# Last two groups multiplied by halves of their rows, and the last block ended in halves (graph layer, Trainium2)

## The diff under test

The last block's stream stops TensorE's usual products after 14 of 16 groups, and ScalarE copies that sum out of PSUM. The last two groups are multiplied in two passes: first the rows 0 to 255 of both groups, then the rows 256 to 511, each pass in a PSUM bank of its own, with 24 matmuls of 256 columns. VectorE adds each pass to the copied sum (`sum_half`). The second product of the first half stands inside the second pass of TensorE, after 3 of its 8 chunks. Everything behind runs by halves of two tiles; in VectorE's order the second sum stands ahead of the first inversion. In each half ScalarE normalises one tile and VectorE the other, and each half has its own store. Mean and variance come from `bn_aggr`, one tile at a time, in place of five operations over all tiles, and the inversion has four steps that wait in place of five; both of these hold for all blocks. The hardware loops on ScalarE, VectorE and TensorE are replaced by code written out for each block, and blocks go round the four banks throughout.

```diff
 def bank_of(b):
-    return b % BANKS if b < STEADY - 1 else 2 + b % 2
+    return b % BANKS
...
+LAST_BANK = bank_of(LAST)
+HALF_BANKS = (bank_of(LAST - 3), bank_of(LAST - 2))
...
-            sp.wait_ge(normed_ready, BLOCKS)
-            sp.wait_ge(last_normed_ready, 1)
-            sp.dma_start(out_rows[LAST], rows[LAST % 2].rearrange("p t d -> p (t d)"))\
-              .then_inc(out_stored[LAST % 2], 16)
...
+            for half in (0, 1):
+                sp.wait_ge(half_normed_by_act, half + 1)
+                sp.wait_ge(half_normed_by_dve, half + 1)
+                part = slice(half * HALF_TILES, (half + 1) * HALF_TILES)
+                sp.dma_start(out_rows[LAST, :, half * HALF_TILES * D:(half + 1) * HALF_TILES * D],
+                             rows[LAST % 2][:, part, :].rearrange("p t d -> p (t d)"))\
+                  .then_inc(out_stored[LAST % 2], 16)
...
-            with act.Fori(STEADY // 2, BLOCKS // 2 - 1) as pair:
-                stream(2 * pair, [End(2 * pair - 1, 1, 3, RING)])
-                stream(2 * pair + 1, [End(2 * pair, 0, 2, RING)])
-            stream(LAST - 1, ends_in(LAST - 1))
             stream(LAST, ends_in(LAST), last=True)
...
-            copy_y(LAST, 3, 0, TILES // 2)
-            copy_y(LAST, 3, TILES // 2, TILES)
-            gate_agg(LAST, 1, tile_by_tile=True)
-            root(LAST)
-            normalize(LAST, 1, TILES // 2)
+            last_parity = LAST % 2
+
+            act.wait_ge(out_stored[last_parity], 8 * (LAST - last_parity))
+            copy_y(LAST, LAST_BANK, rest=HALVED_ROWS)
+            gate_half(LAST, last_parity, 0)
+            root_half(0)
+            gate_half(LAST, last_parity, 1)
+            normalize_half(last_parity, 0)
+            root_half(1)
+            normalize_half(last_parity, 1)
...
+            def sum_half(half):
+
+                dve.wait_ge(half_used, half + 1)
+                part = slice(half * HALF_TILES, (half + 1) * HALF_TILES)
+                both = y_t[:, part, :].rearrange("d t p -> d (t p)")
+                nc.vector.tensor_tensor(both, both, y_acc[:, HALF_BANKS[half], 0:HALF], ALU.add)                  .then_inc(half_summed, 1)
...
+            def take_moments(t):
+                return nc.vector.bn_aggr(moments[:, t, :], stats[:, t, :])
...
+            def find_half_moments(parity, half):
+                tiles = range(half * HALF_TILES, (half + 1) * HALF_TILES)
+                for t in tiles:
+                    dve.wait_ge(half_mixed, t + 1)
+                    take_stats(parity, t).then_inc(half_stats_ready, 1)
+                for t in tiles:
+                    dve.wait_ge(half_stats_ready, t + 1)
+                    last = take_moments(t)
+                last.then_inc(half_moments_ready, 1)
...
-            mix(LAST, 1, tile_by_tile=True)
-            moments(LAST, 1)
-            invert(LAST)
-            dve.wait_ge(rstd_ready, BLOCKS)
-
-            for t in range(TILES // 2, TILES):
-                last = nc.vector.tensor_scalar(rows[1][:, t, :], rows[1][:, t, :],
-                                               rstd[:, t:t + 1], shift[:, t:t + 1],
-                                               ALU.mult, ALU.add)
-            last.then_inc(last_normed_ready, 1)
+            last_parity = LAST % 2
+            dve.wait_ge(y_copied, TILES * BLOCKS)
+            sum_half(0)
+            mix_half(LAST, last_parity, 0)
+            find_half_moments(last_parity, 0)
+            sum_half(1)
+            invert_half(0)
+            mix_half(LAST, last_parity, 1)
+            find_half_moments(last_parity, 1)
+            normalize_half(last_parity, 0)
+            invert_half(1)
+            normalize_half(last_parity, 1)
...
+            def multiply_halves(s):
+                groups = range(GROUPS - HALVED_ROWS, GROUPS)
+                for half in (0, 1):
+                    for g in groups:
+                        for c in range(GROUP_CHUNKS):
+                            chunk = g * GROUP_CHUNKS + c
+                            if half == 0 and c % EDGE == 0:
+                                pe.wait_ge(low_ready, CHUNKS * s + chunk + EDGE)
+                            if half == 1 and chunk == CHUNKS - HALVED_ROWS * GROUP_CHUNKS + 3:
+
+                                pe.wait_ge(half_summed, 1)
+                                pe.wait_ge(gated_ready, TILES * s)
+                                second_product(0, HALF_TILES)
+                            part = slice(c * BLOCK + half * HALF, c * BLOCK + (half + 1) * HALF)
+                            for n, (x_part, adj_part) in enumerate(
+                                    ((x_high, adj_high), (x_high, adj_low), (x_low, adj_high))):
+                                last = nc.tensor.matmul(
+                                    y_acc[:, HALF_BANKS[half], 0:HALF],
+                                    x_part[:, chunk, :], adj_part[:, g % RING, part],
+                                    start=(g == groups[0] and c == 0 and n == 0),
+                                    stop=(chunk == CHUNKS - 1 and n == 2))
+                    last.then_inc(half_used, 1)
...
+            stream(LAST, LAST_BANK, ends_in(LAST), groups=GROUPS - HALVED_ROWS)
+            multiply_halves(LAST)
+            pe.wait_ge(half_summed, 2)
+            second_product(HALF_TILES, TILES)
```

More of the change, by code:

```diff
@@ L42 @@
 BANKS = 4
+HALVED_ROWS = 2
+HALF = BLOCK // 2
+HALF_TILES = TILES // 2
 X_SLOTS = 4
@@ L59, in end_begins @@
     return max(GROUPS * (b + 1) + RING, WOVEN_GROUPS + 2 + SPACING * b)
-STEADY = 10
-assert all(end_begins(b) == GROUPS * (b + 1) + RING for b in range(STEADY - 1, BLOCKS))
-assert all(end_begins(b) + AT.store < GROUPS * STEADY for b in range(STEADY - 1))
 def bank_of(b):
-    return b % BANKS if b < STEADY - 1 else 2 + b % 2
+    return b % BANKS
 assert all(end_begins(b) < GROUPS * c for c in range(WOVEN, BLOCKS) for b in range(c)
@@ L83, in groups_until @@
 def groups_until(b):
-    if isinstance(b, int) and b < WOVEN:
-        return WOVEN_GROUPS - WOVEN + b + 1
-    return GROUPS * (b + 1)
+    return WOVEN_GROUPS - WOVEN + b + 1 if b < WOVEN else GROUPS * (b + 1)
+LAST_BANK = bank_of(LAST)
+HALF_BANKS = (bank_of(LAST - 3), bank_of(LAST - 2))
 def build(nc, adj_groups, x_rows, gate_w, w_agg, out_rows):
@@ L119, in build @@
         stats = sbuf("stats", [P, TILES, 6])
[L120 to L124, removed]
+        moments = sbuf("moments", [P, TILES, 2])
         eps = sbuf("eps", [P, 1])
@@ L130, in build @@
         product = sbuf("product", [P, TILES])
-        factor = sbuf("factor", [P, TILES])
         rstd = sbuf("rstd", [P, TILES])
@@ L161, in build @@
         stats_ready = semaphore("stats_ready")
-        variance_ready = semaphore("variance_ready")
+        moments_ready = semaphore("moments_ready")
         std_ready = semaphore("std_ready")
@@ L165, in build @@
         normed_ready = semaphore("normed_ready")
-        last_normed_ready = semaphore("last_normed_ready")
-        merge_step = semaphore("merge_step")
+        half_used = semaphore("half_used")
+        half_summed = semaphore("half_summed")
+        half_mixed = semaphore("half_mixed")
+        half_stats_ready = semaphore("half_stats_ready")
+        half_moments_ready = semaphore("half_moments_ready")
+        half_std_ready = semaphore("half_std_ready")
+        half_rstd_ready = semaphore("half_rstd_ready")
+        half_invert_step = semaphore("half_invert_step")
+        half_normed_by_act = semaphore("half_normed_by_act")
+        half_normed_by_dve = semaphore("half_normed_by_dve")
         invert_step = semaphore("invert_step")
@@ L221, in _ @@
             load_pieces(end, SLOTS - 1, last_piece_landed)
-            sp.wait_ge(normed_ready, BLOCKS)
-            sp.wait_ge(last_normed_ready, 1)
-            sp.dma_start(out_rows[LAST], rows[LAST % 2].rearrange("p t d -> p (t d)"))\
-              .then_inc(out_stored[LAST % 2], 16)
-            for parity in (0, 1):
-                sp.wait_ge(out_stored[parity], 16 * BLOCKS // 2)
+            for half in (0, 1):
[5 more added lines that the diff above has]
+                  .then_inc(out_stored[LAST % 2], 16)
+            sp.wait_ge(out_stored[0], 16 * BLOCKS // 2)
+            sp.wait_ge(out_stored[1], 16 * (BLOCKS // 2 + 1))
         @block.scalar
@@ L258, in split_x_high, with copy_y @@
                   .then_inc(x_high_ready, GROUP_CHUNKS)
[L260 to L268, removed]
+            def copy_y(b, bank, rest=0):
+                act.wait_ge(group_used, groups_until(b) - rest)
+                nc.scalar.activation(y_t.rearrange("d t p -> d (t p)"), y_acc[:, bank, :], ACT.Copy)\
+                  .then_inc(y_copied, TILES)
@@ L269, in gate_agg, with gate_tile @@
+            def gate_tile(b, parity, t):
+                nc.scalar.activation(rows[parity][:, t, :], agg[:, t, 0:D], ACT.Relu,
+                                     scale=gate[:, b, t:t + 1]).then_inc(gated_ready, 1)
```

(173 more changed lines are left out.)

## What the kernel has to compute

```python
# x (8192, 128), adj (8192, 8192), w (8192,), W_agg (128, 128), all float32
agg = relu((adj @ x) @ W_agg)
s = sigmoid(w)[:, None]
y = x + s * agg + (1 - s) * x
out = (y - mean(y)) / sqrt(var(y) + 1e-5)      # over the 128 features of a row
```

## The kernel as it stood

| what | us |
|---|---|
| median of 3 runs | 735.33 |
| the profiled execution's own time | 735.47 |
| its span in the trace | 733.6 |
| TensorE busy | 715.4 (98%) |
| VectorE busy | 645.7 (88%) |
| ScalarE busy | 551.6 (75%) |
| granted TensorE clock, mean | 0.998 |
| last store of 256 KB, issue to landing | 2.0 |

### Profiler output for the unedited kernel

The page is one execution under the profiler, slowest core; times in us unless marked ns, Lnnn a source line. Parts: engine busy times, 40 slices in busy tenths (PEclk is TensorE's granted clock), DMA queues, the critical chain, the costliest instruction groups (busy, mean ns, idle before and its releaser), DMA issues.

```text
span 733.6 us, 9503 instructions
## 1 busy us (share of the span) xinstructions
PE 715.4 (98%) x3200; PEld 591.9 (81%) x3200; DVE 645.7 (88%) x601; ACT 551.6 (75%) x440; POOL 50.6 (7%) x20
## 2 busy tenths in 40 slices
PE   5999999999999999999999999999999999999995
PEld 3778888788888888888888888888888888888884
DVE  4989999999999899999999989899898999889894
ACT  5877777878786877778777777777777776877772
POOL 0000000010101010110101010010101001010010
PEclk9999999999999999999999999999999999999999
DMA  8999999999999999999999999999999999999920
GB/s 356 417 419 418 419 417 420 422 420 421 420 422 406 396 365 402 367 411 362 404 359 396 377 399 372 421 350 401 377 374 419 347 407 373 382 402 358 414 98 15
DMA packets 42081, 277.37 MB, mean 378 GB/s; under 512 B 4800, under 2 KB 4928, under 8 KB 9536
## 3 DMA queue, kind: packets, MB, share of 16 engines
q1 hardware_dynamic: 39600, 272.91, 93.1%
q10 hardware_dynamic: 2448, 4.03, 1.5%
HBM read 272.73 MB, written 4.19 MB: 377 GB/s over the span
## 4 chain that ended last, share of the span: by engine, by line
PE 80%; DMA 14%; DVE 3%; ACT 2%; SPq 1%; issue 0%; ACTq 0%; DVEq 0%
PE y_acc L493 78%; DMA adj_raw<-adj_groups 14%; DVE adj_low L349 2%; PE agg L472 2%; ACT adj_high L235 2%; SPq L185 0%; SPq L200 0%; DVE x_stage L374 0%; DVE stats L383 0%; ACT x_stage L289 0%; SPq L191 0%; SPq L193 0%; ACT y_t L264 0%; ACTq L91 0%; ACT x_stage L277 0%
## 5 line engine op out<-in xcount | busy, mean ns | idle before, releaser
L349 DVE TENSOR_TENSOR adj_low<-adj_raw,adj_high 128x2048 fp32r<-128x2048 f32 (+1 forms) x261 | 579.9, 2252 | 67.7 <-ACT adj_high L235 66.8
L235 ACT ACTIVATE adj_high<-adj_raw 128x2048 fp32r<-128x2048 f32 (+1 forms) x261 | 488.3, 1883 | 140.8 <-PE y_acc L493 108.8
L493 PE MATMUL y_acc<-adj_high,x_high 128*128 128x512 f32 x1024 | 401.5, 392 | 9.8 <-DVE adj_low L349 9.8
L493 PE MATMUL y_acc<-adj_low,x_high 128*128 128x512 f32 x1024 | 399.4, 390 | 0.0
L493 PE MATMUL y_acc<-adj_high,x_low 128*128 128x512 f32 x1024 | 399.2, 390 | 0.0
L493 PEld LDWEIGHTS y_acc<-adj_high,x_high 128*128 128x128 f32 x1024 | 192.8, 188 | 52.2 <-issue 10.9
L493 PEld LDWEIGHTS y_acc<-adj_high,x_low 128*128 128x128 f32 x1024 | 192.8, 188 | 40.3
L493 PEld LDWEIGHTS y_acc<-adj_low,x_high 128*128 128x128 f32 x1024 | 192.8, 188 | 39.2
L541 POOL TENSOR_TENSOR residual<-x_high,x_low 128x512 f32<-128x512 f32 x16 | 50.4, 3152 | 652.2 <-DVE rows L374 275.3
L289 ACT ACTIVATE rows<-rows,shift,rstd 128x128 f32<-128x128 f32 x32 | 13.2, 484 | 12.7 <-DVE shift L424 12.7
L289 ACT ACTIVATE x_stage<-x_stage,shift,rstd 128x128 f32<-128x128 f32 x30 | 12.4, 484 | 12.5 <-DVE shift L424 12.5
(11 more groups left out here) (24 smaller groups left out, 43.9 us busy)
## 6 DMA issues: line engine op xcount, KB each, us to landing
adj_raw<-adj_groups SPq DMA_DIRECT2D x254, 1024.0 KB, 7.8
x_stage<-x_rows SPq DMA_DIRECT2D x16, 256.0 KB, 17.1
adj_raw<-adj_groups SPq DMA_DIRECT2D x4, 512.0 KB, 5.7
out_rows<-rows ACTq DMA_DIRECT2D x8, 256.0 KB, 6.7
out_rows<-x_stage ACTq DMA_DIRECT2D x7, 256.0 KB, 7.0
out_rows<-x_stage SPq DMA_DIRECT2D x1, 256.0 KB, 2.0
weights<-w_agg ACTq DMA_DIRECT2D x1, 64.0 KB, 5.0
gate_logits<-gate_w ACTq DMA_DIRECT2D x1, 32.0 KB, 3.0
```

The costliest lines, as they stand in the source:

```text
L235: nc.scalar.activation(adj_high[:, ring_slot, part], adj_raw[:, slot, part], ACT.Copy).then_inc(high_ready, end - first)
L349: nc.vector.tensor_tensor(adj_low[:, g % RING, part], adj_raw[:, g % SLOTS, part], adj_high[:, g % RING, part].bitcast(F32), ALU.subtract)\
L493: last = nc.tensor.matmul(y_acc[:, bank, :], x_part[:, chunk, :], adj_part[:, g % RING, part], start=(chunk == 0 and n == 0), stop=(chunk ...
```

## A guess before measuring

TensorE was taken to bound the kernel from about 136 us on, so only the tail could move. Issue 1.2 us earlier, after TensorE's added work, plus 0.2 for the store gave 1.4 us: 733.9 us, range 733.3 to 735.0.

## Measured

Run time stayed within half a per cent, down by 0.27%.

| | before | changed |
|---|---|---|
| median, us | 735.33 (7 runs, 735.29 to 735.83) | 733.16 (7 runs, 733.04 to 734.05) |
| ratio to before | | 0.9973, 95% interval 0.9962 to 0.9983 |
| profiled execution, us | 735.47 | 733.16 |
| its span, us | 733.6 | 731.4 |
| a later pair of series, us | 735.36 (21 runs, 734.78 to 736.18) | 733.29 (11 runs, 732.98 to 735.12), ratio 0.9975 (0.9966 to 0.9984) |

The kernel became 2.17 us faster (0.3%), against 1.4 us forecast. The median lies 0.14 us under the low end of the stated range (733.3), and the interval of the ratio leaves out no change.

The account below looks back on a forecast made before the run.

Parts of the forecast that it names:

- What bounds the kernel: Whole kernel: TensorE bounds it from about 136 us on, with 144 products in 32.67 us, 0.227 us each.
- the written-out streams: All blocks: writing the streams out buys nothing, and the new banks remove no wait.
- The cost on TensorE: Last two groups: half products add 0.3 us, four pulled-ahead passes 0.45; last product ends near 724.9 instead of 724.16.
- the bounds 0.114 and 0.13: Last two groups on TensorE: expected time in us of one half product of 256 columns.
- The strongest other side: Last two groups: half products take 0.19 us each, 9.1 us instead of 5.4; about 737.5 us, no chance of its own.
- The chain behind the last product: Last product to last store's issue: two tiles left, 5.0 us where there were 7.0; issue at about 729.9.
- a like delay: Behind the last product: second product follows the 0.4 us addition with a delay like that behind the copy it replaces.
- The last store: End of kernel: second store carries half the bytes of one that took 2.0 us; 0.2 us allowed.
- The sum: Whole kernel: total gain 1.4 us, 0.19%, just at the line between same and faster.
- The chances: Whole kernel's outcome: faster 0.47, same 0.43, slower 0.10.
- the shorter merge and inversion: Behind the last product: five merge steps become two aggregations, and the inversion loses one of six dependent steps.

## Looking back

### Why the prediction was right in direction and short in size

**Main cause.** The kernel became 2.17 us faster because TensorE multiplies the last two groups in two passes, so that the first half of the last block is ended, up to its square root, while the second pass still runs; only two tiles are left behind the last product. From the last product to the issue of the last store it takes 4.58 us instead of 6.97, for 0.75 us more on TensorE. With the products whole again, but VectorE, ScalarE and the stores still working by halves, it took 7.29 us and the kernel 735.36 us, the time of before. So what counts is what TensorE's second pass covers, not the halving as such. The shorter aggregation and inversion are the smaller part: with them alone and the last block's end whole the kernel took 734.95 us.

**What bounds the kernel, and the written-out streams: right.** I said that TensorE bounds the kernel after the first 136 us and that writing out the streams buys nothing. With the streams written out alone the kernel took 735.38 us against 735.29 beside it. The chain of the kernel before passes from the loads to TensorE here:

```profile
113.18 17.04 DMA adj_raw<-adj_groups
...
136.37 13.85 PE y_acc L493 x60
```

From this start to the start of the last block it takes 554.23 us, and between 554.21 and 554.26 in every other trace of the kernels run here, so nothing in the written-out streams or in the operations changed for all blocks moves it.

**The cost on TensorE: right, 0.75 us forecast and 0.75 measured.** I had taken 0.12 us for a half product from the bounds 0.114 and 0.13. Measured are 3.95 us for 33, 0.120 each, while the full product takes 0.227, so two halves cost 0.013 us more than one whole (0.3 us over the 24 products of the last two groups). The four second-product passes inside took 0.45 us. The Trainium skill, "TensorE: Matmul & The Clock Gate", section "Back-to-back issue gap", gives N / 2.4 + 2.5 ns for an isolated product of N columns, which makes an estimate of 109 ns at 256 columns and 216 ns at 512. The trace shows 120 and 227 ns where each product has a weight load of its own, about 11 ns above both. For a stream of weight loads and products the same section gives about 131 ns at 512 columns; this trace doesn't agree, and its 227 ns decides.

**The strongest other side, a half product paced by its weight load at 0.19 us: did not occur.** The weight load of a half product shows 187 to 192 ns in the trace, and yet the half products start every 0.120 us: loads and products overlap. (At 0.19 us each, 48 of them take 3.4 us more than at 0.12, so the time of that rival comes out at 737.3 us rather than the 737.5 I gave.)

**The chain behind the last product: the mechanism right, the count too long, 5.0 us forecast and 4.58 measured.** This is the term that was mis-sized. I had counted the steps behind the last product for two tiles in place of four. The addition (0.43 us) and the mix (0.61) came as forecast. The way from last product to gated tile became shorter, 1.02 us instead of the 1.17 of before that I had called a like delay, and so did the way from gate to mix, 0.40 for 0.48. The two statistics took 0.39 for about 0.45, start to start. For the aggregation I had no measured price; with the other steps as I took them, the 5.0 us leave about 0.4 for it (an estimate from the steps of before), and it took 0.26. These four, 0.15, 0.08, 0.06 and 0.14 us, all lean to the same side and add up to the 0.4 us. For an fp32 addition of two tensors the Trainium skill, "VectorE: DVE Perf Modes", section "The TRN2 errata", gives (N + 151) / 0.96 ns, measured there at 512 and 2048 columns; at 256 that makes an estimate of 424 ns. The trace agrees with 0.42 us, though one operand lies in PSUM.

**The last store: nearly right.** I allowed 0.2 us for half the bytes; from issue to the end of the span it took 2.21 us instead of 2.47, that is 0.26, good to about 0.1 us.

**The sum.** Forecast: -0.75 + 2.0 + 0.2, about 1.4 us. Measured in the trace: -0.75 + 2.39 + 0.26 = 1.90 us. The medians differ by 2.17 and, in a later pair of series, by 2.07 us. Of the first pair of traces 0.30 us lies ahead of the last block; when the changed kernel ran again, that block began at 690.64 us, level with the 690.60 of before, and the tail was the same. Over all traces taken here the last block begins at 690.20 to 690.64 us and TensorE's unbroken work at 135.96 to 136.43, in step with each other and not with what was changed. So that part is scatter of the first 136 us, which the loads bound. The range began at 733.3 and the median was 733.16, just outside it: the count behind the last product was 0.4 us too long. The 0.17 to 0.27 us by which the medians exceed the 1.90 of the traces are of the size of that scatter and of the rounding of the spans; no run separates them further. The chances, 0.47 for faster and 0.43 for same, had their line near 0.2%; the measured gain is 0.27%, with an interval of 0.17 to 0.38% that holds this line.

**What I had not seen: the parts lean on each other.** I had added the shorter merge and inversion as terms of their own. With the end whole they take 0.53 us out of the chain (6.97 to 6.44; medians 735.29 and 734.95, an interval that includes no change). With the end in halves they take out 1.02 us: with the old operations put back the kernel took 734.35 us. Of this, 0.32 us arise since the old, longer operations of the first half hold up the second sum (by 0.13) and then the second half's mix (by 0.19). The rest is the second half's own chain, where aggregating two tiles (0.26 us) saves more against the merge (about 0.74) than aggregating four (0.41). The same holds of the order: with the first inversion put back ahead of the second sum, the sum waited until 725.85 though its pass had ended at 724.84, and the kernel took 734.52 us. I had said only that the inversion fits behind the second addition; that it must stand there, and not ahead of it, is 1.0 us in the chain (5.57 us for 4.58), about half of the gain.

### What to carry to other kernels

When the last block's end is a chain of small dependent operations over several tiles, cut the last products so that some tiles finish early, and size the last pass to cover the first part's chain. Here 3.27 us of the first half (sum to root) fit beside a pass of 24 half products and 4 short ones, 3.33 us long, for 0.75 us more on TensorE. No shorter or longer pass was run, so that this size is the best one is not shown. Splitting only the engines behind TensorE gave nothing here (735.36 us). In the in-order queue of the engine that serves both parts, put the step on the critical chain ahead of everything that isn't, and shorten the hidden part too: it costs once it sticks out.

### What the runs showed of the hardware

- A product of 256 columns with a new weight load each time starts every 0.120 us and one of 512 every 0.227 us, at a granted clock of 1.00 (2.4 GHz). The fixed part, 2 x 0.120 - 0.227, is 0.013 us, so that halving 24 products costs 0.3 us.
- On VectorE a dependent operation over two or four columns with a wait before it starts about 0.20 us after the one it waits for (724.58 and 724.78 in the changed kernel with the five merge operations put back), an independent one without a wait 0.08 us after (724.24 and 724.32). Which of the two, dependence or wait, costs the 0.12 us is not shown. What counts in such chains is the number of dependent steps and not the columns: over two columns the inversion of six operations took 1.05 us, and over four 1.07 us.
- The last store took 1.7 us from issue to landing with 128 KB and 2.0 us with 256 KB, so most of it doesn't shrink with the bytes. The Trainium skill, "DMA: Bandwidth & Descriptors", section "Anatomy of one DMA — SWDGE (gpsimd) path", fits about 2.0 us fixed plus bytes / 436 GB/s, for the path of GpSimd; on SyncE's queue the whole store of 128 KB, 1.7 us, was shorter than that fixed part alone.
